# Graph layers on one core: the sort entries' multiplication moved from VectorE to GpSimd

**Trace summary.** The page is one execution under the profiler, slowest core; times in us unless marked ns, Lnnn a source line. Parts: engine busy times, 40 slices in busy tenths (PEclk is TensorE's granted clock), DMA queues, the critical chain, the costliest instruction groups (busy, mean ns, idle before and its releaser), DMA issues.

```text
span 2625.1 us, 76025 instructions
## 1 busy us (share of the span) xinstructions
PE 2085.2 (79%) x17354; PEld 1779.2 (68%) x17354; DVE 1663.1 (63%) x5331; ACT 1099.1 (42%) x4051; POOL 1692.2 (64%) x1616
## 2 busy tenths in 40 slices
PE   2795788888888879999999757888887888888872
PEld 2673687787777868888888656666666666666661
DVE  5867777787788565665656665555555555555557
ACT  1100222222233343333333345666666666666653
POOL 0206767777777147777777227777777777777764
PEclk8665889999999989999999779999999999999995
DMA  3003323232323144333333245555555555555541
GB/s 84 1 0 85 83 69 74 70 75 71 76 67 80 44 111 100 93 93 93 94 100 96 53 135 155 159 157 157 157 157 155 158 157 156 159 157 157 156 135 49
DMA packets 286629, 277.49 MB, mean 106 GB/s; under 512 B 76112, under 2 KB 247384, under 8 KB 286552
## 3 DMA queue, kind: packets, MB, share of 16 engines
q0 software_dynamic: 62720, 154.24, 21.7%
q1 hardware_dynamic: 223832, 122.35, 17.2%
HBM read 255.93 MB, written 19.67 MB: 105 GB/s over the span
## 4 chain that ended last, share of the span: by engine, by line
PE 26%; POOL 22%; issue 21%; DVE 15%; DMA 9%; DVEq 5%; ACT 1%; SPq 1%; POOLq 0%; ACTq 0%
POOL msg L678 22%; DMA msg<-rows,picked 8%; PE bank L890 6%; PE bank L870 4%; PE bank L923 3%; PE bank L800 3%; DVE raw L1542 2%; DVE hot L1445 2%; PE bank L879 2%; PE bank L854 2%; DVEq L1466 2%; PE bank L811 1%; DVE rankT L1568 1%; PE bank L856 1%; PE bank L862 1%
## 5 line engine op out<-in xcount | busy, mean ns | idle before, releaser
L678 POOL DMA_INDIRECT msg<-rows,picked x1568 | 1622.4, 1035 | 626.0 <-issue 465.5
L1039 ACT ACTIVATE kept<-bank,weightS 128x128 f32<-128x128 f32 x1372 | 382.3, 374 | 792.1 <-PE bank L879 765.6
L854 PE MATMUL bank<-bwin,kept 128*128 128x128 f32 x1568 | 362.3, 313 | 190.7 <-DMA msg<-rows,picked 80.6
L854 PEld LDWEIGHTS bank<-bwin,kept 128*128 128x128 f32 x1568 | 235.7, 190 | 347.2 <-issue 252.2
L1475 DVE TENSOR_TENSOR S<-S,bank 128x128 f32 x784 | 224.7, 287 | 309.5 <-PE bank L862 299.8
L890 PE MATMUL bank<-Hn,kept 64*128 64x128 f32 x5488 | 374.9, 285 | 1.6 <-DVE S L1514 0.5
L879 PE MATMUL bank<-T,Hn 128*128 128x128 f32 x2744 | 367.3, 284 | 9.5 <-issue 9.5
L870 PE MATMUL bank<-hot,msg 128*128 128x128 f32 x1568 | 261.7, 298 | 124.9 <-DVE S L1487 53.6
L890 PEld LDWEIGHTS bank<-Hn,kept 64*128 64x128 f32 x5488 | 332.0, 192 | 29.7 <-ACT kept L1039 2.5
L879 PEld LDWEIGHTS bank<-T,Hn 128*128 128x128 f32 x2744 | 327.3, 193 | 36.5 <-issue 9.6
L1094 ACT ACTIVATE kept<-bank 128x128 f32<-128x128 f32 x784 | 213.9, 273 | 278.2 <-PE bank L846 258.5
(11 more groups left out here) (232 smaller groups left out, 2073.5 us busy)
## 6 DMA issues: line engine op xcount, KB each, us to landing
bwin<-brows SPq DMA_DIRECT2D x784, 64.0 KB
lines<-lists SPq DMA_DIRECT2D x196, 192.0 KB
msg<-rows,picked POOLq DMA_INDIRECT x1568
rows<-T SPq DMA_DIRECT2D x21, 448.0 KB, 3.7
lines<-lists SPq DMA_DIRECT2D x28, 224.0 KB
picked<-srcT SPq DMA_DIRECT2D x224, 3.5 KB
rows<-Hn SPq DMA_DIRECT2D x7, 448.0 KB, 2.8
brows<-S SPq DMA_DIRECT2D x7, 448.0 KB, 4.4
```

The costliest lines, as they stand in the source:

```text
L678: pool.indirect_dma_start(out=msg[:, slot, 0:width], out_offset=None, in_=table[:, :], in_offset=bass.IndirectOffsetOnAxis(ap=picked[:, n, ...
L854: pe.matmul(bank[6 + j % 2][:, 0:H], hotT[:, j % 4, :], bwin[:, j % RING, :], start=True, stop=False)
L1039: act.activation(kept[:, w % KEPT, :], got_bank(n, k), ACT.Copy, scale=weightS[:, ds(i * WINDOWS + w, 1)]).then_inc(s_evac, 1)
```

**Old kernel.**

| | us |
|---|---|
| median of 3 runs | 2642.67 (2634.75 to 2651.54) |
| profiled execution | 2626.84 (span 2625.1) |

**Reference program.**

```python
def gcn_conv(x, edge_index, edge_weight, W, b, num_nodes):
    row, col = (edge_index[0], edge_index[1])
    deg = jax.ops.segment_sum(edge_weight, col, num_segments=num_nodes)
    dis = jnp.where(deg > 0, jax.lax.rsqrt(jnp.where(deg > 0, deg, 1.0)), 0.0)
    norm = dis[row] * edge_weight * dis[col]
    xl = x @ W
    msg = xl[row] * norm[:, None]
    out = jax.ops.segment_sum(msg, col, num_segments=num_nodes)
    return out + b
...
edge_feat = jnp.concatenate([x[src], x[tgt]], axis=1)
h = jax.nn.relu(edge_feat @ W1 + b1)
w = jax.nn.sigmoid(h @ W2 + b2)[:, 0]
agg = jax.ops.segment_sum(w[:, None] * x[src], tgt, num_segments=x.shape[0])
```

**Patch.** The multiplication leaves VectorE, which keeps the place matrix (one `s_put` a half). GpSimd does it in layer 0: that of the first half between gathers 16 and 17 of the unit (counted from 0), that of the second half between gathers 4 and 5 of the next unit (after the last unit, behind everything). It counts `s_entry`, for which TensorE's sorts wait beside `s_put`, and VectorE before it overwrites the members.

```diff
--- before.py
+++ after.py
@@ -356,6 +356,7 @@
         s_member = sem("s_member")
         s_rank = sem("s_rank")
         s_put = sem("s_put")
+        s_entry = sem("s_entry")
         s_sorted = sem("s_sorted")
         s_copied = sem("s_copied")
         s_flat = sem("s_flat")
@@ -680,9 +681,29 @@
                         in_offset=bass.IndirectOffsetOnAxis(ap=picked[:, n, j % RING:j % RING + 1], axis=0),
                     ).then_inc(lane.gathered[slot], 16)
 
-                with pool.Fori(0, count // UNIT) as i:
+                def entries(i, half):
+                    pool.wait_ge(s_member, i + 1)
+                    wait(pool, s_sorted, i * 2 + half)
+                    of_half = member.rearrange("p (w t) -> p t w", t=PER)[:, half * HALF:(half + 1) * HALF, :]
+                    pool.tensor_tensor(entry, of_half.unsqueeze(2).to_broadcast([P, HALF, RECS, WINDOWS]),
+                                       recs[:, :, ds(i * PER + half * HALF, HALF)].rearrange(
+                                           "p r t -> p t r").unsqueeze(3).to_broadcast([P, HALF, RECS, WINDOWS]),
+                                       ALU.mult).then_inc(s_entry, 1)
+
+                def unit(i):
                     for j in range(UNIT):
                         gather(i, j)
+                        if lane is main and layer == 0:
+                            if j == 4 and not (isinstance(i, int) and i == 0):
+                                entries(i - 1, 1)
+                            if j == 16:
+                                entries(i, 0)
+
+                unit(0)
+                with pool.Fori(1, count // UNIT) as i:
+                    unit(i)
+                if lane is main and layer == 0:
+                    entries(PAIRS - 1, 1)
 
             for layer in range(3):
                 if layer < 2:
@@ -919,6 +940,7 @@
                         if c:
                             return
                         pe.wait_ge(s_put, i * 2 + (half + 1))
+                        pe.wait_ge(s_entry, i * 2 + (half + 1))
                         for t in range(HALF):
                             last = pe.matmul(
                                 bank[7][half * PLACE:(half + 1) * PLACE, 0:RECS * WINDOWS],
@@ -1530,21 +1552,17 @@
                     if c:
                         return
                     wait(dve, s_rank, i * 2)
+                    wait(dve, s_entry, i * 2)
                     chain(i, 1, dve.tensor_tensor(
                         by_window(member), by_window(iotaW),
                         windowT[:, ds(i * PER, PER)].unsqueeze(1).to_broadcast([P, WINDOWS, PER]), ALU.is_equal))
                     dve.tensor_tensor_scan(through, resets, member, 0.0, ALU.mult, ALU.add).then_inc(s_member, 1)
 
-                def entries(i, half):
+                def places(i, half):
                     at = slice(half * HALF, (half + 1) * HALF)
                     dve.tensor_tensor(placeOf, iota[:, 0:PLACE].unsqueeze(1).to_broadcast([P, HALF, PLACE]),
-                                      rankT[:, at].unsqueeze(2).to_broadcast([P, HALF, PLACE]), ALU.is_equal)
-                    dve.tensor_tensor(entry, halves(member, half).rearrange("p w t -> p t w").unsqueeze(2).to_broadcast(
-                                          [P, HALF, RECS, WINDOWS]),
-                                      recs[:, :, ds(i * PER + half * HALF, HALF)].rearrange(
-                                          "p r t -> p t r").unsqueeze(3).to_broadcast([P, HALF, RECS, WINDOWS]),
-                                      ALU.mult).then_inc(s_put, 1)
-
+                                      rankT[:, at].unsqueeze(2).to_broadcast([P, HALF, PLACE]),
+                                      ALU.is_equal).then_inc(s_put, 1)
                 def rank_part(k):
                     at = bank_windows(k)
                     return dve.tensor_tensor(ranked[:, at], bank[6 + k % 2][:, 0:at.stop - at.start],
@@ -1567,13 +1585,13 @@
                     wait(dve, s_sorted, i * 2)
                     chain(i, 4, dve.tensor_reduce(rankT[:, :], by_window(ranked).rearrange("p w t -> p t w"),
                                                   AX.X, ALU.add))
-                    entries(i, 0)
+                    places(i, 0)
 
                 def second(i, c):
                     if c:
                         return
                     dve.wait_ge(s_sorted, i * 2 + 1)
-                    entries(i, 1)
+                    places(i, 1)
 
                 def keep(i, c):
                     if c:
```

**Forecast.** It took layer 0 to be paced by TensorE and VectorE handing each other work, with GpSimd's order delaying the second sort. Gain 2.5 us, loss 7.4 us, times 14 bins, about 69 us more: 2709 us, range 2645 to 2775.

**After the run.** Change in run time: +5.1%.

| | us |
|---|---|
| before, median of 4 runs | 2647.11 (2634.75 to 2663.73) |
| after, median of 4 runs | 2785.39 (2773.08 to 2790.50) |
| ratio after to before | 1.051, 95% interval 1.046 to 1.056 |
| profiled execution after | 2790.5 (span 2788.7) |

The account below looks back on a forecast made before the run.

Parts of the forecast that it names:

- plus 4.9 us a bin: Layer 0: each bin gains 2.5 us and loses 7.4 us; over 14 bins about 69 us slower.
- the second sort would start 10.8 us after tile 20: Layer 0, TensorE: five gathers, GpSimd's multiplication and hand-over delay the second sort to 10.8 us after tile 20, before 3.4 us.
- This term, 7.4 us of loss a bin: Layer 0, second sort: its later start after tile 20 costs each bin 7.4 us.
- the first sort would start 2.5 us earlier: Layer 0, TensorE: with no multiplication on VectorE, the first sort waits for the places alone, gaining about 2.5 us.
- such a hold-up: Layer 0: GpSimd's multiplication may be held up by VectorE or hold VectorE up; no size given.
- a bin for about 46 us: Layer 0 before the change: one bin of 28 gathered tiles was taken to last about 46 us.
- a loop through GpSimd alone: Layer 0 check: unit's last tiles, 21 gathers, first multiplication, then five gathers and the second; 51.4 us against 46.
- the 50.9 us of the sum: Layer 0: the predicted bin after the change, about 46 us plus 4.9 us.

**Why the prediction had the direction right and the size wrong.**

In layer 0 each of the 14 bins has two half sorts on TensorE, and each of them needs one of the multiplications that the change moved. The main cause of the loss is the place of the second multiplication in GpSimd's order. It stands behind a gather that GpSimd may start only when TensorE has ended tile 20 of the unit, and behind four more gathers. TensorE needs its result right after that tile. In a bin of layer 0 the second sort therefore stood 7.7 us, where it had stood 0.34 us. The changed kernel took 2785 us, 5.1% more than the kernel before. With that operation moved to the end of its own unit, 5 gathers and the wait earlier, it took 2674 us (2.0% more than the kernel before measured beside it); with it moved up by four gathers, 2691 us (1.9% more); with it back on VectorE, 2658 us (1.3% more); and with the other multiplication back on VectorE and this one left, 2768 us (5.3% more).

The prediction forecast 2709 us, plus 4.9 us a bin. The time was 2785 us, with plus 10.0 us a bin (58.0 against 48.1 us). Step by step:

- It said that the second sort would start 10.8 us after tile 20, made of 0.8 us hand-over, five gathers of 6.8 us together, and 3.2 us for the multiplication. The trace has 0.8, 6.7 and 3.2 us, and 0.15 us more to the sort, which starts 10.8 us after the tile. This term, 7.4 us of loss a bin, was exact. The 3.2 us came by scaling another operation of GpSimd, 2.08 us for 896 columns.
- It said that the first sort would start 2.5 us earlier, as VectorE no longer multiplies in front of it. This step failed. The stop before it went only from 3.5 to 2.85 us, and a new stop of 1.3 us appeared ahead of it; together with 0.3 us more at the start of the unit, the gain of 2.5 us became a loss of 0.9 us. The cause is that VectorE stands still while GpSimd multiplies: a build of 0.95 us took 4.27 us beside the first multiplication (3.22 us). The prediction named such a hold-up as possible and gave it no price. One more multiplication put on GpSimd in the kernel before, for which nobody waits, cost 4.5 us a bin and 1.8% of the time: 2.7 us in stops for VectorE, the rest mostly at the lower clock. With only the first multiplication on GpSimd the kernel was 1.3% slower than before, so the half of the change that was in good order gained nothing.
- It left TensorE's clock out of the sum. In the two bins compared, TensorE's busy time for the same 414 or so instructions rose from 40.3 to 42.6 us. Both sorts took 4.2 and 4.5 us at a granted clock of 0.59 and 0.54, where they had taken 2.6 us at 1.00. The kernel before had this too, in part or for the whole of its first sort, in 9 of 14 bins; the prediction did not look there, and took a bin for about 46 us where the mean is 48.1 us.

In those two bins this closes: stops 7.37 - 0.69 + 1.32 + 0.29 = 8.3 us, busy time 2.3 us, together 10.6 us, and the bins are 47.45 and 58.03 us long. Over eight bins, from the fifth on, the means are 8.3 us of stops and 1.7 us of busy time, together 10.0 us. Fourteen times 10 us is 140 us, and the loss measured is 138 us. That is closer than the pieces warrant: in the traces the thirteen intervals from first sort to first sort grew by 126 us together, and layer 0 by 130 us.

The prediction checked its sum by adding up a loop through GpSimd alone: 7.4 us from the second sort to the end of the unit's last tiles, 34.0 us for 21 gathers and the first multiplication, 10.0 us for five gathers and the second; 51.4 us, near the 50.9 us of the sum. The agreement was luck. In the trace these parts are 9.4 us (the sort runs at the lower clock), 35.3 us and 10.0 us, with 0.8 us of hand-over that the check left out. That makes 55.5 us, and the bin is 58.0 us: at gather 0 of the next unit GpSimd stands 2.6 us for TensorE, so the loop does not run through GpSimd alone.

What the hold-up is: the Trainium skill, page "SBUF — State Buffer", section "Who interferes with whom", says that VectorE and GpSimd share a pair of SBUF ports, and that a VectorE instruction with two SBUF inputs contends with a GpSimd instruction that reads SBUF. In its section "Summary: rules for kernel authors" it says that of two such instructions the second one to issue blocks until the first is done. The trace agrees on the length: 4.27 us is 0.95 us plus GpSimd's 3.22 us and 0.1 us more. It does not show the order: the record of the held build starts 0.22 us ahead of GpSimd's, and with both multiplications in their own unit one build was held (4.59 us) whose record starts 0.56 us ahead. The f32 `tensor_scalar` builds were held in the same way (0.95 to 3.87 us), and a `tensor_reduce` beside GpSimd's multiplication was not (2.58 us against 2.48).

Three things stay open. What lowers the clock under the sorts is not known: 24 idle matmuls in the 7.7 us stop left the sort at 4.23 us in eight bins of ten, with a stop of 2.3 us in front of it. With the multiplication moved earlier, and stops of at most 1.7 or 2.1 us, the second sort took 2.6 us in every bin from the fourth on. Why the bin is 58.0 us in three kernels alike (the changed one, the one with the first multiplication back on VectorE, the one with the stop filled by matmuls) is not known either; in the latter two TensorE's stops, or stops and filling together, are 0.5 to 0.7 us shorter than in the first, and its own matmuls take about as much longer. And the preparation ahead of layer 0, untouched code, took 207 to 230 us in different traces, so some 20 us of a difference between two single executions is none of the change's.

**What to carry to other kernels.**

Before moving an operation into another engine's stream, ask what that stream waits for ahead of the place, and whether the consumer of the result is what it waits for: here one placement cost 5% and another, five gathers earlier, 2%. A two-input operation on GpSimd can stand in VectorE's way and not beside it. Count its whole duration (3.2 us here, for 2.5 us taken off) as lost to VectorE too, where VectorE has builds like these to do at that time; a `tensor_reduce` lost 0.1 us. Price a named risk, even roughly: VectorE's stand-still had been named in this prediction and stood in no term of its sum.

**What the hardware showed that was not expected.**

GpSimd's multiplication (128x1372, 3.2 us) holds VectorE's builds up for its full length, f32 `tensor_tensor` and f32 `tensor_scalar` alike: 0.95 to 4.27 us and 0.95 to 3.87 us.

In the other direction, VectorE's same multiplication, with a bf16 input, held a gather of GpSimd in the kernel before: the gather at 530.93 us took 3.42 us, where many take 0.94 us and the same gather took 0.99 us in the trace after, beside no such operation.

```profile
531.00 2.51 DVE L1542 TENSOR_TENSOR raw<-raw,recs 128x1372 f32<-128x1372 bf16 x1
```

In the trace after, a gather beside VectorE's `tensor_tensor_scan` of 3.02 us (574.99 us) took 3.76 us, and an f32 build of 896 columns (599.22 to 600.31 us) stretched the gather beside it to 1.35 us, while three gathers beside a `tensor_reduce` of 2.5 us took 0.94 us each. The Trainium skill's page "SBUF — State Buffer", section "Who interferes with whom", reports of a probe that `tensor_tensor` did not stall GpSimd's DMAs; this one did, by 2.5 us, and here the measurement decides. (These gathers read their row numbers, `picked`, from SBUF; whether that makes the difference no run shows.)

Last, 5.5 us of idle matmuls, 2.3 us ahead of a sort, did not keep its clock up: the sort's granted clock was 0.60.
